# A graph network on one core: the degree histogram by ramps on ScalarE, and first groups started ahead of stage barriers

### What is the reference?

```python
def _graphconv(h, src_idx, dst_idx, W, b, n):
    deg_out = segment_sum(ones, src_idx, n); deg_in = segment_sum(ones, dst_idx, n)
    hs = h * rsqrt(max(deg_out, 1))[:, None]
    agg = segment_sum(hs[src_idx], dst_idx, n)
    return agg * rsqrt(max(deg_in, 1))[:, None] @ W + b
h  = relu(_graphconv(x, src, dst, W1, b1, N))
h  = relu(_graphconv(h, src, dst, W2, b2, N))
x1 = layernorm(x + h)
edge = relu(concat(x1[src], x1[dst]) @ We1 + be1) @ We2 + be2
agg  = segment_sum(edge, dst, N)
mesh = relu(concat(x1, agg) @ Wn1 + bn1) @ Wn2 + bn2
out  = layernorm(x1 + (x1 + mesh))
```

### Which lines change?

The column operand of the histogram is no longer a one-hot row made by VectorE but a ramp made by ScalarE, relu(c + 1 - code), in float16. The bank then holds sums of ramps, and VectorE takes the second difference along the columns to get the counts. VectorE's compares are spread anew around the two placings. SP issues the row loads of the first four groups of stages 1 and 2 ahead of its `tables_complete`, as soon as the first stores of the stage before are done. In stage 2 TensorE and ScalarE turn and multiply the rows of groups 0 and 1 before the loop, and ScalarE's `tables_complete` comes behind that; TensorE's own is dropped there. In stage 1 TensorE turns a group's own rows before it waits for one-hots and gathers. In stage 2 ScalarE issues a chunk's store after the next chunk's copy, the root and the normalisation.

```diff
-                nc.vector.tensor_scalar(hist_hotc[k], iota_c[:, :], hcol[:, t:t + 1], None, ALU.is_equal).then_inc(f_hot, 1)
+            act.wait_ge(keys_set, 1)
+            def ramp(t, k):
+                wait(act, f_hist, t - DEPTH + 1)
+                nc.scalar.activation(hist_hotc[k], iota_c[:, :], ACT.Relu, bias=ramp_at[:, t:t + 1]).then_inc(f_ramp, 1)
+            for t in range(NORM):
+                ramp(t, t % DEPTH)
             act.wait_ge(f_recip, 1)
             nc.scalar.activation(ndst[:, :], ndst[:, :], ACT.Sqrt).then_inc(f_norm, 1)
...
-            places(0)
             for t in range(TURN):
                 hots(t, t % DEPTH)
+            places(0)
+            for t in range(TURN, TURN2):
+                hots(t, t % DEPTH)
             dve.wait_ge(f_in, 1)
             places(1)
...
-            step(nc.vector.tensor_scalar(deg_out[:, :], pA[1][:, 0:G * B], 1.0, None, ALU.add))
+            nc.vector.tensor_copy(steps[:, 1:2], pA[1][:, 0:1])
+            step(nc.vector.tensor_copy(ramp_sum, pA[1][:, 0:G * B]))
+            step(nc.vector.tensor_tensor(steps[:, 2:G * B + 1], ramp_sum[:, 1:G * B], ramp_sum[:, 0:G * B - 1], ALU.subtract))
+            step(nc.vector.tensor_tensor(count_f, steps[:, 1:G * B + 1], steps[:, 0:G * B], ALU.subtract))
+            step(nc.vector.tensor_scalar(deg_out[:, :], count_f, 1.0, None, ALU.add))
...
             for t in range(NC):
-                if t in (0, TURN):
-                    degrees_in(t // TURN)
+                if t in (TURN, TURN2):
+                    degrees_in(t // TURN2)
                 hist(t, t % DEPTH, start=t == 0, stop=t == NC - 1)
...
+                firsts = [At(k, k, 0) for k in range(4)]
+                if s:
+                    sp.wait_ge(phases[0].hot_set if s == 1 else phases[1].summed, G)
+                    for g in firsts:
+                        sp.wait_ge(phases[s - 1].stored[g.r], 16)
+                        load(g, fx, (x, hs_tab, x1_tab)[s], ph.x_in)
...
+                if s:
+                    tables_complete(sp, s - 1)
                 pipeline(sp, body, (3, 0, 0)[s], lag, 2)
...
                     if s < 2:
-                        after(pe, ph.hot_set, g)
                         pe.wait_ge(ph.x_in[g.r], 16 * g.u + 16)
                         if s == 0:
+                            after(pe, ph.hot_set, g)
                             after(pe, ph.scaled_msg, g)
-                        else:
-                            landed(pe, ph.gathered, g, 2)
                         after(pe, ph.evacuated, g, 2)
                         for i in range(B):
                             nc.tensor.matmul(pA[g.b][:, i * P:(i + 1) * P], (v3(mT[g.b][:, :]) if s == 0 else fx[g.r])[:, i, :], ident[:, :],
                                              start=i == 0, stop=False, is_transpose=True, skip_group_check=True)
+                        if s == 1:
+                            after(pe, ph.hot_set, g)
+                            landed(pe, ph.gathered, g, 2)
                         sums(pA[g.b], fr[g.r] if s else fm[g.b], fhot[g.b], False, True).then_inc(ph.summed, 1)
...
-                    c = at(EDGES - 1)
-                    if c:
-                        after(act, ph.parted, c)
-                        act.dma_start(msg_tab[bass.ds(c.g * P, P), :], chunk_parts[c.r].rearrange("p k d -> p (k d)")).then_inc(ph.chunk_stored[c.r], 16)
                     c = at(EDGES)
                     if c:
                         after(act, ph.chunk_turned, c)
                         after(act, ph.chunk_mixed, c, 2)
                         nc.scalar.copy(fe[c.b][:, 0:2 * P], pA[1][:, 0:2 * P]).then_inc(ph.chunk_copied, 1)
                     if at(-2):
                         root(at(-2))
                     if at(-3):
                         normalise(at(-3))
+                    d = at(EDGES - 1)
+                    if d:
+                        after(act, ph.parted, d)
+                        act.dma_start(msg_tab[bass.ds(d.g * P, P), :], chunk_parts[d.r].rearrange("p k d -> p (k d)")).then_inc(ph.chunk_stored[d.r], 16)
...
+                if s == 2:
+                    for g in (At(0, 0, 0), At(1, 1, 0)):
+                        evacuate(g)
+                    for g in (At(0, 0, 0), At(1, 1, 0)):
+                        root_messages(g)
+                    tables_complete(act, s - 1)
                 pipeline(act, body, (4, 2, EDGES)[s], (0, 3, 3)[s])
...
+                if s == 2:
+                    for g in (At(0, 0, 0), At(1, 1, 0)):
+                        stage_a(g)
+                    for g in (At(0, 0, 0), At(1, 1, 0)):
+                        stage_b(g)
                 pipeline(pe, body, (5, 2, EDGES)[s], 1 if s == 2 else 0)
```

More of the change, by code:

```diff
@@ L259, in gnn @@
         dense_i = [flat(ga[1])[:, P + k * G:P + (k + 1) * G].bitcast(I32) for k in range(3)]
-        hrow = sb("hrow", [P, G]); hcol = sb("hcol", [P, G])
+        hrow = sb("hrow", [P, G]); hcol = sb("hcol", [P, G]); ramp_at = sb("ramp_at", [P, G])
         dense_src = sb("dense_src", [P, G], I32); dense_dst = sb("dense_dst", [P, G], I32)
@@ L292, in gnn @@
         count_i = flat(xT[0])[:, 0:G * B].bitcast(I32)
+        ramp_sum, steps, count_f = flat(aT[0])[:, 0:G * B], flat(aT[1])[:, 0:G * B + 1], flat(mT[0])[:, 0:G * B]
         low_i = flat(xT[1])[:, 0:G * B].bitcast(I32)
@@ L317, in gnn @@
         keys_set = own("keys_set"); keys_turned = own("keys_turned"); slots_set = own("slots_set")
-        f_hot = own("f_hot"); f_hist = own("f_hist"); f_hp = own("f_hp"); f_in = own("f_in"); f_recip = own("f_recip"); f_norm = own("f_norm")
+        f_hot = own("f_hot"); f_ramp = own("f_ramp"); f_hist = own("f_hist"); f_hp = own("f_hp"); f_in = own("f_in"); f_recip = own("f_recip"); f_norm = own("f_norm")
         f_degt = own("f_degt"); f_deg16 = own("f_deg16"); f_tabs = own("f_tabs"); f_fuse_pe = own("f_fuse_pe"); f_fuse = own("f_fuse"); f_parts = own("f_parts"); f_parts_in = own("f_parts_in")
         f_clean = own("f_clean"); padded = own("padded"); root_set = own("root_set"); root_parts = own("root_parts"); root_saved = own("root_saved")
-        bias_parts = own("bias_parts"); bias_saved = own("bias_saved"); bias_in = own("bias_in"); both_set = own("both_set"); rows_set = own("rows_set"); rows_saved = own("rows_saved"); counts_split = own("counts_split"); bias_step = own("bias_step"); pad_stored = own("pad_stored")
+        bias_parts = own("bias_parts"); bias_saved = own("bias_saved"); bias_in = own("bias_in"); both_set = own("both_set"); rows_set = own("rows_set"); rows_saved = own("rows_saved"); counts_split = own("counts_split"); bias_step = own("bias_step")
         class Phase:
@@ L375, in gnn @@
         FIRST, REST = CLEAN // 8, (G - CLEAN) // 2
-        TURN, LAST = 18, 56
+        TURN, TURN2, LAST = 18, 40, 62
+        NORM, ROOTS = 84, 90
         hist_hot, hist_hotc = [], []
@@ L379, in gnn @@
             at = CLEAN * 2 * D + k * (P + G * B) // 2
-            pair = early_flat[:, at:at + (P + G * B) // 2].bitcast(BF16)
+            pair = early_flat[:, at:at + (P + G * B) // 2].bitcast(F16)
             hist_hot.append(pair[:, 0:P])
@@ L427, in after, with later @@
             wait(eng, semaphore, at.g + (1 - back))
+        def later(g):
+            return g and not (isinstance(g.g, int) and g.g < 2)
         def landed(eng, semaphore, at, dmas=1, back=0):
@@ L760, in fast_sync @@
             sp.wait_ge(padded, 11)
-            sp.dma_start(msg_tab[NC * P:(NC + 1) * P, :], fd[0][:, 0:3 * D]).then_inc(pad_stored, 16)
+            sp.dma_start(msg_tab[NC * P:(NC + 1) * P, :], fd[0][:, 0:3 * D]).then_inc(f_tabs, 16)
             sp.wait_ge(bias_parts, 1)
@@ L773, in fast_sync @@
                 ph = phases[s]
-                if s:
-                    tables_complete(sp, s - 1)
                 if s == 0:
                     sp.wait_ge(rows_saved, 16)
[L778 to L786, removed]
                 if s == 2:
@@ L793, in fast_sync @@
                         sp.dma_start(vedge[0:3, h, :], parts[1]).then_inc(f_parts_in, 16)
-                    sp.wait_ge(f_tabs, 16 * 4)
-                    sp.wait_ge(pad_stored, 16)
+                    sp.wait_ge(f_tabs, 16 * 5)
                 lag = 7 if s == 1 else 6
@@ L825, in body @@
                     g = at(0)
-                    if g and s == 2 and isinstance(g.g, int) and g.g < 4:
+                    if g and s and isinstance(g.g, int) and g.g < 4:
                         g = None
@@ L866, in body @@
                             sp.dma_start(out[bass.ds(g.g * GN, GN), :].rearrange("(p i) d -> p i d", i=B), fo[g.r][:, :, :]).then_inc(ph.stored[g.r], 16)
+                firsts = [At(k, k, 0) for k in range(4)]
[5 more added lines that the diff above has]
+                if s == 1:
+                    sp.wait_ge(phases[0].mixed, G)
+                    for g in firsts:
```

(60 more changed lines are left out.)

### Where does the old version spend its time?

The page is one execution under the profiler, slowest core; times in us unless marked ns, Lnnn a source line. Parts: engine busy times, 40 slices in busy tenths (PEclk is TensorE's granted clock), DMA queues, the critical chain, the costliest instruction groups (busy, mean ns, idle before and its releaser), DMA issues.

```text
span 1359.0 us, 37255 instructions
## 1 busy us (share of the span) xinstructions
PE 1173.9 (86%) x7085; PEld 875.1 (64%) x7207; DVE 1107.6 (81%) x4422; ACT 981.7 (72%) x2782; POOL 632.1 (47%) x627
## 2 busy tenths in 40 slices
PE   1175999999999687888888389999999999999996
PEld 1151777877887576777777356666666666666663
DVE  6899888888888498899999458887878787878786
ACT  3202677777777498999999547777777777777775
POOL 3082777777700476667767243333333333333300
PEclk9987999999999899999999789999999999999998
DMA  1011577777766588899999535555555555555553
GB/s 38 5 31 42 161 213 206 216 216 208 212 193 188 171 267 271 270 289 287 288 292 291 173 101 169 169 166 169 167 168 166 167 168 166 167 165 169 165 154 108
DMA packets 190951, 245.79 MB, mean 181 GB/s; under 512 B 44075, under 2 KB 96705, under 8 KB 190904
## 3 DMA queue, kind: packets, MB, share of 16 engines
q1 hardware_dynamic: 155576, 209.31, 50.4%
q0 software_dynamic: 18816, 25.76, 7.5%
q10 hardware_dynamic: 16512, 10.23, 2.3%
HBM read 170.22 MB, written 87.77 MB: 190 GB/s over the span
## 4 chain that ended last, share of the span: by engine, by line
PE 65%; DVE 16%; issue 8%; ACT 4%; DMA 4%; SPq 1%; DVEq 1%; ACTq 0%; another core or an unknown queue 0%; POOL 0%; POOLq 0%
PE pA L1457 8%; PE pD L1545 6%; PE pB L1517 6%; PE pC L1553 6%; PE pC L1555 6%; PE pB L1512 6%; PE pC L1457 5%; PE pA L1471 5%; PE pA L1478 3%; PE pA L1485 2%; PE pB L1493 2%; DVE fst L1178 2%; PE pB L1494 2%; DMA t<-srow_tab 2%; ACT z L1332 2%
## 5 line engine op out<-in xcount | busy, mean ns | idle before, releaser
L913 POOL DMA_INDIRECT early<-in_x_dram,sidx x196 | 220.9, 1127 | 125.0 <-issue 92.2
L1512 PEld LDWEIGHTS pB<-w,aT 128*128 128x128 f32 x1568 | 206.0, 192 | 23.3
L1512 PE MATMUL pB<-w,aT 128*128 128x128 f32 x1568 | 206.7, 275 | 3.8
L913 POOL DMA_INDIRECT ga<-hs_tab,sidx x100 | 104.2, 1042 | 132.9 <-DMA hs_tab<-go 84.9
L1295 ACT ACTIVATE go<-early,fnm,frs 128x128 f32<-128x128 f32 x350 | 145.2, 488 | 0.0
L1307 ACT COPY aT<-pA 128x512 f32<-128x512 f32 x196 | 115.2, 588 | 36.9 <-PE pA L1457 31.2
L1295 ACT ACTIVATE late<-early,fnm,frs 128x128 f32<-128x128 f32 x336 | 139.3, 486 | 0.5 <-DVE fnm L1154 0.5
L913 POOL DMA_INDIRECT ga<-x_tab,dense_src x50 | 49.8, 996 | 177.0 <-issue 154.5
L1379 ACT ACTIVATE mT<-pC,bn1c 128x512 f32<-128x512 f32 x98 | 67.4, 687 | 87.8 <-PE pC L1557 44.1
L1238 DVE TENSOR_TENSOR aT<-pC,early 128x512 f32<-128x512 f32 x98 | 67.8, 692 | 72.5 <-PE pC L1457 72.5
L913 POOL DMA_INDIRECT late<-hs_tab,sidx x96 | 100.6, 1048 | 38.1 <-issue 38.1
(11 more groups left out here) (289 smaller groups left out, 2982.9 us busy)
## 6 DMA issues: line engine op xcount, KB each, us to landing
early<-in_x_dram SPq DMA_DIRECT2D x97, 256.0 KB
early<-msg_tab SPq DMA_DIRECT2D x196, 96.0 KB, 2.0
hs_tab<-go SPq DMA_DIRECT2D x50, 256.0 KB
gx<-hs_tab SPq DMA_DIRECT2D x50, 256.0 KB
x_tab<-go SPq DMA_DIRECT2D x50, 256.0 KB
gx<-x_tab SPq DMA_DIRECT2D x50, 256.0 KB
gx<-in_x_dram SPq DMA_DIRECT2D x49, 256.0 KB
out_dram<-go SPq DMA_DIRECT2D x49, 256.0 KB, 2.7
```

The lines of the kernel that those rows point to most:

```text
L913: nc.gpsimd.indirect_dma_start(out=dest, out_offset=None, in_=(x, hs_tab, x1_tab)[s][:, :], in_offset=bass.IndirectOffsetOnAxis(ap=index, ...
L1512: last = nc.tensor.matmul(pB[g.b][:, i * P:(i + 1) * P], aT[g.b][:, i * P:(i + 1) * P], (w1 if s == 0 else w2)[:, :], start=False, stop=i ...
```

### How long did it take before?

| quantity | value |
|---|---|
| time, median of 3 (lowest to highest) | 1353.73 us (1352.61 to 1356.19) |
| the profiled execution: its time, its span | 1361.03 us, 1359.0 us |
| busy: TensorE, VectorE, ScalarE, GpSimd | 86%, 81%, 72%, 47% |
| the two VectorE placings of in-degrees (L1046), each | 6.7 us, the first from 66.40 us |
| histogram matmuls on TensorE (L1409) | 98, from 79.1 to 126.2 us |
| ten of these in one row, with operands ready | 3.45 us |
| stage 1, 560 to 700 us: ScalarE, VectorE busy; DMA share | 137.26, 130.38 of 140 us; 0.91 |
| the stretch between stages 1 and 2, 760 to 780 us: TensorE busy | 2.52 of 20 us |
| stage 2, 850 to 1300 us: TensorE, ScalarE busy | 440.17, 343.99 of 450 us |

### What did the forecast say?

It took the histogram as bound by VectorE, then ScalarE after the change, and the stage behind it by TensorE. Gains of 13 + 3 + 6 = 22 us gave 1332 us, range 1320 to 1344.

### Did it help?

The kernel now needs 1.1% less time.

The kernel after takes 1340.66 us (median of 4; 1337.87 to 1341.82), the kernel before 1354.18 us (median of 4) beside it: a ratio of 0.989, 95% interval 0.9876 to 0.9905. On a second chip the same kernel took 1348.32 us (9 executions) beside 1356.65 us (23), a ratio of 0.994, 0.9916 to 0.9965. Both times it is faster, by 8 to 14 us. The ratios leave out executions more than 1.5% above the fastest of their kernel, the medians do not. The two profiled executions differ by 20 us (spans of 1359.0 and 1339.0 us), so some of that 20 is chance.

The account below looks back on a forecast made before the run.

Parts of the forecast that it names:

- the histogram: Out-degree histogram ahead of stage 0: moving the wide operand from VectorE to ScalarE nets 13 us, kept by a TensorE-bound stage.
- the first barrier: Between stages 0 and 1: row loads issued before the fusing let TensorE start 3 us earlier.
- Second barrier: Ahead of stage 2: later store saves 5 us over four or five chunks, early turning 1 us more; 6 us together.
- the price of a ramp: Histogram on ScalarE: 392 columns estimated at about 0.41 us from clears' pitches, 98 of them 40 us.
- the ring of buffers: Histogram: TensorE is held by two placings of in-degrees, so the 24 buffers stop ScalarE some 4 us each time.
- The last matmul: End of the histogram: last matmul near 111 us instead of 126.22, with two differences and copy adding 1.5 us.
- the gathers would set the start: First barrier: with row loads issued earlier, gathers set TensorE's start, 3 us earlier.
- a shorter chunk: Second barrier: later store lets the copy overlap, chunk 3.55 to about 2.2 us; four or five chunks save 5 us.
- turning two groups early: Second barrier, start of stage 2: early turning of two groups saves 1 us more.
- The floor named for it, two gathers: Second barrier: a chunk takes about 2.2 us, no less than two gathers.
- The way to slower that the prediction named: Stage 2 loop: later store or new order adds 0.3 us TensorE wait in 93 steps, 28 us, ending 1360; slower 0.03.

### Why the prediction came out right in the whole and wrong in its parts

The forecast was 1332 us, 1320 to 1344, from 1354; measured were 1340.66 us. The direction and the range held, but the sum of 13 us for the histogram, 3 for the first barrier and 6 for the second did not: the runs show some 10, 1 and less than nothing. That the time fell inside the range owes something to luck, as 5 us of the 13.5 gained there have no cause that a run here shows; on the second chip the kernel after took 1348.32 us and gained 8.3.

**Main cause: the histogram on ScalarE.** Put alone into the old kernel it took 1346.03 us beside 1356.65 (ratio 0.9935, 0.991 to 0.996), as much as the whole change gave on the same chip (0.994, 0.9916 to 0.9965). VectorE no longer makes the 392-wide operand, the counts are ready at 117.1 instead of 127.2 us, and stage 0, where TensorE is busy for 301 of 306 us, keeps those 10 us.

**The step that was mis-sized: the price of a ramp.** It was put at 0.41 us, from clears of 128 and 512 columns that come every 0.20 and 0.50 us. A ramp comes every 0.515 us. The ramp reads its bias from an operand per partition, and the clears have none. Rows of the same engine bear this out, though no run changes the operand alone: a square root of 392 columns without a bias pointer is followed by the next instruction after 0.43 us (105.96 to 106.39) in the kernel after, and in the kernel before an ACTIVATE of 512 columns that reads its bias from `be1c` took 691 ns, where a clear of 512 took 612:

```profile
L1374 ACT ACTIVATE early<-pB,be1c 128x512 f32<-128x512 f32 x98 | 67.7, 691 | 1.5 <-PE pB L1517 1.4
```

So the better row stood in the trace before. 98 x 0.1 us is 10 us too little; against that, the ring of buffers was expected to stop ScalarE twice for 4 us and did so once for 0.71. The last matmul ended near 114.8 us, not 111, and 3 of the expected 13 us went. The Trainium skill, "ScalarE: Activation LUTs", section "What ACT_TABLE_LOAD costs", gives 280 ns + 0.833 ns per column for an ACTIVATE with a bias pointer, and an overlap of 93 ns between neighbours: 607 ns and a pitch of 513 ns at 392 columns, as an estimate. The trace agrees: 607 ns and 515 ns.

**First barrier: right in kind, smaller.** That the gathers would set the start once the row loads came early is what the chain shows (a gather of 3.35 us, then TensorE). From the last output of stage 0 to the first of stage 1 it took 15.2 to 15.3 us in three traces without this part and 13.3 to 14.9 in four with it, 1 us or so, not 3. With the stage 1 part alone in the old kernel the time was no better (1.0026, 1.0 to 1.0052).

**Second barrier: the step that failed.** 5 us were expected from a shorter chunk and 1 us from turning two groups early. The chunk (128 edges, whose messages are made ahead of the loop) did go from 3.55 to 2.15 us. The floor named for it, two gathers, did not bind: in the kernel after, pairs of gathers are issued 2.61 us apart (747.06 and 749.67), and the chunks passed faster because gathers had run ahead. Still, from the last store of stage 1 to the end the kernel after needs 594.8 us in both its traces, the old one 592.1 and 591.3. With the order at the start of stage 2 put back in the kernel after it needs 594.2, so 2 to 3 us in this stretch are not due to that order. Three things took the gain:

- TensorE runs in program order, and the multiplications of two groups stood ahead of the first chunk. TensorE had waited 13 us, the granted clock was at its lower level, 1.2 GHz (0.50 from 740 to 760 us), and they took 1.7 and 2.0 us. The first chunk's copy came 12.4 us after the last store instead of 8.9, and 11.6 in a second trace, where the second multiplication took 1.1 us. Without the early turning it was 8.4 us, the second message sum came 28.2 us after the store instead of 32.7 and 30.9 (32.2 in the old kernel), and the kernel took 1341.38 us beside 1348.32. So the shorter chunk is worth 4 us there, and the early turning costs about as much where it was to save 1.
- Behind the third chunk its split, a store (1.7 us) and a load of the message tile (2.1 us) now stand on the chain, 7.3 us from the end of that chunk's messages to the first sum. Before, TensorE turned its groups in that time. In this wait the clock stayed low (0.60 granted from 760 to 780 us), and the first sum took 1.44 us instead of 0.66, so the second sum came 6.4 to 6.6 us after the first instead of 5.0.
- The loop got slower. 90 steps took 511.9 to 513.4 us in the four traces with the store ahead of the copy, 515.1 to 517.0 in the three with the store behind it, some 3 us. It is lost in every fourth step, where TensorE pauses ahead of the sums. This is the chain before (L1457) and after (L1492):

```profile
1055.33 0.45 issue
1055.78 0.38 PE pC L1457 x2
```
```profile
1034.05 0.57 issue
1034.63 0.38 PE pC L1492 x2
```

The chain names no releaser for this pause, but the landings do: it is the wait for the group's message tile. SyncE issues that tile's two loads, the second at 1053.8 us before and at 1032.7 after, and they land 1.8 to 2.0 us later (the load of a message tile before and after, then the time to landing before):

```profile
L824 SPq DMA_DIRECT2D early<-msg_tab x2: 333/340/347, 1052.7 to 1053.8; - x2
L816 SPq DMA_DIRECT2D early<-msg_tab x2: 338/345/352, 1031.5 to 1032.7; - x2
DMA to landing us min/median/max: 1.8/1.9/1.9
```

In all seven traces compared, each pause of over 0.1 us (22 to 24 in each) ends 0.09 to 0.12 us after such a landing. Just ahead of these loads SyncE's own loop turns, and SyncE then loads a register with the tile's place. In this step that takes 0.70 us on average in the four traces with the store ahead and 0.78 to 0.84 in the three with it behind, 2 to 3 us over 22 pauses. The way to slower that the prediction named, a little longer wait of TensorE in each of 93 steps, was there, but at 0.03 us a step instead of 0.3. Why the register load takes longer with the later store stays open.

**What else stays open.** 10 us from the histogram and 1 us from the barrier, less 3 us in stage 2, make 8 us: what the second chip showed (1356.65 to 1348.32). The first showed 13.5. The rest would lie in stage 1, which took 284.0 to 294.4 us in traces with the change and 289.2 to 295.3 without. There TensorE's wait for one-hots (30.9 us) became a wait for the row loads (17.4 or 27.0 us), which may be why turning rows earlier brings no sure gain. Whether stage 1 is on average faster in the full kernel was not settled. Nor is it settled why, on the second chip, the change without its early turning gained 15.3 us (1341.38 beside 1356.65), some 5 more than the histogram alone: behind stage 1 its trace is only 1 us shorter (591.0 beside 592.0).

### What carries over to other kernels?

Price an instruction moved to another engine by a row of that engine with the same kinds of operands, a bias from a pointer above all, and not only by its width. Before work is put ahead of a barrier on an engine that runs in order, ask what stands behind it and at which clock it will run; here two groups of early work delayed a chain that everything waited for. When a wait is taken away, look for the next to end: one-hots gave way to row loads, and the chunk's chain to the round trip of its messages through memory. And where a chain shows a pause without a releaser, look at what landed just before it ended.

### What did the runs show of the hardware?

- An ACTIVATE of 392 float16 columns with a bias pointer took 607 ns and came every 515 ns; clears without a pointer came every 0.50 us at 512 columns.
- Two pauses of TensorE that the chain gives as "issue" (0.45 and 0.57 us) ended 0.09 us after the load of a message tile had landed.
- TensorE's work behind a wait of 13 us ran at the lower clock (0.50 granted from 740 to 760 us): in one trace two 128x512 float32 multiplications took 1.7 and 2.0 us, where they take 0.86 in the loop.
- In stage 1, where the DMA share is near 0.9, the same kernel's stage took 284.0 and 289.4 us in two executions.
